# A two-layer transformer on one core: fewer maxima ahead of the scores in attention, and three reorderings at the ends of the token mixer

**Profile.** One profiled execution on the slowest core, in us unless ns is written; L12 is line 12 of the kernel. 1 busy time (PEld: TensorE's weight loads), 2 busy tenths in 40 slices (PEclk: granted clock), 3 DMA queues, 4 the chain that ended last, 5 costly groups with the idle time before them and its releaser, 6 DMA issues. The chain is left out here.

```text
span 1911.6 us, 27422 instructions
## 1 busy us (share of the span) xinstructions
PE 1585.8 (83%) x7934; PEld 975.2 (51%) x7935; DVE 1294.6 (68%) x2556; ACT 926.1 (48%) x1722; POOL 551.3 (29%) x589
## 2 busy tenths in 40 slices
PE   5859999999997799999975697699992799962980
PEld 3532333333333456666653454599992577751760
DVE  3748888888883258888887598566664688745332
ACT  3643777777775266666654115433331455522430
POOL 5530000000000113333322000466564777001736
PEclk9986999999998899999997798899996899975995
DMA  3542222321211000000001410255564344021785
GB/s 106 170 136 63 66 68 87 98 65 54 63 40 33 1 1 1 22 23 22 23 22 45 196 46 0 80 172 170 165 156 138 99 122 119 26 83 42 189 150 176
DMA packets 103666, 159.47 MB, mean 83 GB/s; under 512 B 17485, under 2 KB 82125, under 8 KB 102861
## 3 DMA queue, kind: packets, MB, share of 16 engines
q1 hardware_dynamic: 83214, 101.96, 16.0%
q0 software_dynamic: 19200, 52.45, 11.7%
q10 hardware_dynamic: 1152, 3.81, 0.6%
HBM read 101.15 MB, written 56.62 MB: 83 GB/s over the span
## 5 line engine op out<-in xcount | busy, mean ns | idle before, releaser
L639 DVE TENSOR_REDUCE arena<-ps 128x1 f32<-128x512 f32 x512 | 322.4, 684 | 65.4 <-PE ps L431 62.2
L589 ACT ACTIVATE arena<-ps 128x512 f32<-128x512 f32 x512 | 293.4, 598 | 105.1 <-PE ps L457 98.7
L1535 POOL DMA_INDIRECT arena<-z_dram,arena x208 | 200.3, 963 | 238.1 <-DVEq L93 137.0
L431 PE MATMUL ps<-arena 96*128 96x512 bf16 x512 | 188.9, 400 | 20.8 <-DMA arena<-split_dram 15.5
L457 PE MATMUL ps<-arena 99*128 99x512 bf16 x512 | 195.6, 387 | 0.2
L1786 PE MATMUL ps<-arena 128*128 128x128 f32 x1152 | 142.0, 276 | 0.0
L1876 POOL DMA_INDIRECT arena<-y_dram,arena x128 | 125.6, 982 | 44.1 <-issue 37.6
L467 PE MATMUL ps<-arena 128*32 128x512 f32 x1024 | 137.3, 608 | 0.7 <-ACT arena L589 0.3
L1786 PEld LDWEIGHTS ps<-arena 128*128 128x128 f32 x1152 | 136.0, 193 | 0.1
L1003 PE MATMUL ps<-arena 128*128 128x256 f32 x512 | 115.6, 384 | 12.6 <-ACT arena L1100 12.6
L1552 ACT ACTIVATE arena<-ps 128x512 f32<-128x512 f32 x104 | 62.3, 599 | 124.5 <-PE ps L1545 124.4
(11 more groups left out here) (262 smaller groups left out, 3098.9 us busy)
## 6 DMA issues: line engine op xcount, KB each, us to landing
y_dram<-arena SPq DMA_DIRECT2D x104, 256.0 KB, 2.3
arena<-split_dram SPq DMA_DIRECT2D x384, 64.0 KB, 2.3
split_dram<-arena SPq DMA_DIRECT2D x8, 1536.0 KB, 5.4
z_dram<-arena SPq DMA_DIRECT2D x16, 512.0 KB, 3.0
zT_dram<-arena SPq DMA_DIRECT2D x8, 512.0 KB
arena<-zT_dram SPq DMA_DIRECT2D x8, 512.0 KB, 7.6
arena<-in_w_gu SPq DMA_DIRECT2D x1, 4096.0 KB, 20.6
out<-arena SPq DMA_DIRECT2D x16, 256.0 KB, 2.5
```

The source lines that it names most:

```text
L431: pe.matmul(ps[:, i % 3, :], q6[0:SROWS, r, h, qt * P:(qt + 1) * P], k6[0:SROWS, r, h, :], start=True, stop=True).then_inc(s1_done, 1)
L589: act.activation(pT[:, kt % 2, h, :], ps[:, 3 + (g * 16 + c) % 3, :], ACT.Exp).then_inc(exp_done, 1)
L639: dve.tensor_reduce(nmax[:, qt, h:h + 1], ps[:, i % 3, :], AX.X, ALU.max, negate=True).then_inc(max_done, 1)
L1535: pool.indirect_dma_start(out=self.x[:, s, n, :], out_offset=None, in_=self.source, in_offset=bass.IndirectOffsetOnAxis(ap=self.d.tokens[: ...
```

**Timings so far.**

| what | value |
|---|---|
| time, median of 3 runs | 1909.79 us (1908.64 to 1910.27) |
| profiled execution, its own time | 1913.77 us |
| its span in the trace | 1911.6 us |
| busy share PE / DVE / ACT / POOL | 83% / 68% / 48% / 29% |
| attention of layer 0 in the trace | about 135 to 606 us |
| mixer in the trace | 606.7 to about 1070 us |
| mean granted TensorE clock | 0.914 of full speed |
| a 64 KB load of queries or keys, issue to landing | 2.3 us median |

**Computes.**

```python
# attention, per batch b and head h (S = 512)
scores = einsum("bqhd,bkhd->bhqk", q, k) / sqrt(DH)
attn = softmax(scores)                         # subtracts the maximum over k
ctx = einsum("bhqk,bkhd->bqhd", attn, v).reshape(B, S, D)
h = layer_norm(x + ctx @ out_proj_w.T + out_proj_b, g1, beta1)
h = layer_norm(h + relu(h @ w1.T + b1) @ w2.T + b2, g2, beta2)

# mixer: z = layernorm(h), each of k, v, r a product of a blend of z[t] and z[t-1]
def step((aa, bb, pp), (kt, vt)):              # over the 512 tokens
    p = maximum(pp, u + kt)
    y = (exp(pp - p) * aa + exp(u + kt - p) * vt) / (exp(pp - p) * bb + exp(u + kt - p))
    p2 = maximum(pp + wn, kt)                  # wn = -exp(w)
    aa, bb, pp = exp(pp + wn - p2) * aa + exp(kt - p2) * vt, exp(pp + wn - p2) * bb + exp(kt - p2), p2
h = h + (sigmoid(r) * y) @ Wo
```

**Change tried.** In attention the maxima run 26 products ahead of the scores and not 32, so `split`, `turn_maxima` and `keep_maxima` of the next group come later within a group: the transposes behind score product 10 (before: behind 3), the copy behind exponential 10 (before: 5). In the mixer the transpose of batch 0 goes behind the last `up` product of batch 1 (before: ahead of its fourth), and ScalarE's copy and blends of batch 0 go behind its relus; for the last batch the scans of `sums` go ahead of the residual of the batch before, the reciprocal and product that make `rT` are done in two halves of the tokens, and the last `out` starts on the first half.

```diff
-        AHEAD = 2
+        LEAD = 26
@@ pe_attn
             turn_maxima(0, 0, 0)
-            for n in range(8):
+            for n in range((LEAD - 16) // 2):
                 maxima(1, 1, n, 1)
@@ pe_attn, step
                     def look(first, end):
-
-                        if not last or u + AHEAD < PAIR:
-                            for i in range(first, end):
-                                maximum(g + AHEAD, u + AHEAD, i // 2, i % 2, pair * 2 + (u + AHEAD) // RING + 1)
+                        for j in range(g * 16 + LEAD + first, min(g * 16 + LEAD + end, GROUPS * 16)):
+                            n = j // 16
+                            maximum(n, n % PAIR, j % 16 // 2, j % 2, n // RING + 1)
+
@@
                     scores(g, u, 3, use)
                     if before:
                         turn_context(g - 1)
-                    if not (last and u == PAIR - 1):
-                        turn_maxima(g + 1, u + 1, g - NG if project else 0)
                     scores(g, u, 4, use)
@@
                     scores(g, u, 10, use)
+                    if not (last and u == PAIR - 1):
+                        turn_maxima(g + 1, u + 1, g - NG if project else 0)
                     look(9, 11)
@@ act_attn, step
-                        if c == 5 and not (last and u == PAIR - 1):
+                        if c == 10 and not (last and u == PAIR - 1):
                             keep_maxima(g + 1, u + 1, pair * 2 + (u - 1) // RING + 1)
@@ dve_attn
-            for g in range(AHEAD):
-                for n in range(16):
-                    maximum(g, n)
-                split(g, g, first=(g == 0))
+            for n in range(16):
+                maximum(0, n)
+            split(0, 0, first=True)
+            for n in range(LEAD - 16):
+                maximum(1, n)
@@ dve_attn, step
                     for n in range(16):
-                        if there:
-                            maximum(g + AHEAD, n)
+                        j = g * 16 + LEAD + n
+                        if j < GROUPS * 16:
+                            maximum(j // 16, j % 16)
+                            if j % 16 == 15:
+                                split(j // 16, j // 16 % PAIR)
...
-                    if there:
-                        split(g + AHEAD, u)
@@ pe_mixer, up
-                    if m == 3 and b >= 1:
+                    if m == 3 and b >= 2:
                         turn_4(b - 1)
...
                     mm.then_inc(ring_done, 1)
+                if b == 1:
+                    turn_4(0)
@@ pe_mixer, out
                 for t in range(TT):
+                    if b == B - 1 and t == 2:
+                        pe.wait_ge(r_ready, B + 1)
@@ act_mixer
-                if 1 <= i <= B:
+                if 2 <= i <= B:
                     keep_z4(i - 1)
                 for n in range(3):
                     next_relu()
-                    if 1 <= i <= B:
+                    if 2 <= i <= B:
                         premix(i - 1, n)
                 next_relu()
+                if i == 1:
+                    keep_z4(0)
+                    for n in range(3):
+                        premix(0, n)
@@ dve_mixer, gate
-                dve.reciprocal(rden, den).then_inc(gated, 1)
-                dve.wait_ge(gated, b + 1)
-                dve.wait_ge(sums4, b * 2 + 2)
-                if b >= 1:
-                    dve.wait_ge(wo_done, b * 2)
-                dve.tensor_tensor(rT, num, rden, ALU.mult).then_inc(r_ready, 1)
+                pieces = 1 if b < B - 1 else 2
+                for h in range(pieces):
+                    part = slice(h * S // pieces, (h + 1) * S // pieces)
+                    dve.reciprocal(rden[:, :, part], den[:, :, part]).then_inc(gated, 1)
+                    dve.wait_ge(gated, b + h + 1)
+                    dve.wait_ge(sums4, b * 2 + 2)
+                    if b >= 1:
+                        dve.wait_ge(wo_done, b * 2)
+                    dve.tensor_tensor(rT[:, :, part], num[:, :, part], rden[:, :, part], ALU.mult).then_inc(r_ready, 1)
@@ dve_mixer, the end
+            sums(B - 1)
             residual_4(B - 2)
-            sums(B - 1)
             fractions(B - 1)
             gate(B - 1)
```

More of the change, by code:

```diff
@@ L679, in step @@
                     g = pair * PAIR + u
-                    there = not last or u + AHEAD < PAIR
                     before = not (first and u == 0)
                     for n in range(16):
-                        if there:
-                            maximum(g + AHEAD, n)
+                        j = g * 16 + LEAD + n
[3 more added lines that the diff above has]
+                                split(j // 16, j // 16 % PAIR)
                         if n == 0 and (u > NG or not first):
```

**After the run.** Change in run time: -1.0%.

The changed kernel takes 1892.26 us (median of 4 runs, 1890.70 to 1892.55); the kernel before, run beside it, 1910.03 us. The ratio is 0.9895 with a 95% interval of 0.9883 to 0.9908: 17.8 us faster. The forecast was 1901.5 us, with a range of 1895 to 1911 us.

The account below looks back on a forecast made before the run. TensorE was taken as busy nearly all the time in steady attention, so only the ends could gain: 1909.8 - 3 + 3 - 3 - 5.5 = 1901.3 us. It predicted 1901.5 us, 8 in 10 between 1895 and 1911.

Parts of the forecast that it names:

- the steady part of attention: Attention's steady groups: TensorE has work nearly all the time, so the same products take the same time; only the ends gain.
- The start of attention: Ahead of the first scores: six fewer of the second group's 16 maxima at VectorE's pace save about 3.5 us.
- The steady groups: In 31 attention groups: later spread of the maxima costs 0.1 us a group, taken as plus 3 us.
- The bubble left by the split: In each attention group: a bubble that VectorE's split leaves today, subtracted from the waits; no separate size given.
- The price side: Each attention group: waits for the maxima's later transfers and of the context's transpose behind the copy, plus 3 us.
- The landing of the spread: Four transfers putting maxima under the queries: the next group's first score waits between nothing and 0.7 us for them.
- The tail of attention: End of attention: some 0.5 us of the start's saving comes back, as those maxima now sit beside scores.
- The mixer's second batch: Mixer, ahead of the first transpose: one more up product fits into TensorE's 7.95 us idle time, minus 3 us.
- The mixer's end: Scans fit VectorE's 8.36 us idle time; logits until 1052.5 bound the last output product's start: minus 5.5 us.
- the halves of the reciprocal: Mixer's end: halves let the last output product (5.88 us) overlap the second reciprocal, within the minus 5.5 us.
- late transfers: Attention, strongest way to the other side: spread 0.5 us or more too late every group, plus 15 us, so 1913 us.

**Why the prediction was wrong, and where it was right.**

The kernel became 17.8 us faster. In the profiles attention gave 8.4 us, with less waiting ahead of its first score, a first group that runs less at half clock, and shorter steady groups; the mixer gave 9.9 us, 8.4 us of it at its second batch and its end. The forecast had 0 and 8.5 us.

The step that failed is the one on the steady part of attention: TensorE has work nearly all the time there, so the same number of products takes the same time, and the later transfers of the maxima then cost 0.1 us in each group, 3 us in all. Measured, groups 1 to 27 took 3.9 us less where the forecast had 2.7 us more for them, which is 6.6 of the 8.4 us that attention gave beyond its forecast. The main cause of the gain beyond the forecast is the place of VectorE's split of the maxima into three bf16 parts. The first third of a group was bound by VectorE, which was busy 4.89 of its 5.43 us with reductions, the residual, the split and the context's division, and TensorE's weight loads for the maxima waited for its reductions (0.61 us at one of them). With the maxima 26 products ahead of the scores and not 32 the split falls into the second third, where VectorE has room; the first third takes 4.74 us, and the whole group 13.46 us and not 13.67 us. With only the transposes of the maxima and ScalarE's copy of them moved later in the group, and the split left where it was, the first third stayed 5.44 us, the group took 14.16 us, and the kernel was slower by a factor 1.0079 (1.0053 to 1.0105).

Point by point:

- **The start of attention** (forecast: six maxima fewer at VectorE's pace, 3.5 us). Right: 16 maxima took 9.18 us, 10 take 5.59 us, and the first score stands 3.6 us earlier in its stage.
- **What the first group does with it.** Not in the forecast. The granted clock was at 0.50 (1.2 GHz) while the maxima were made at VectorE's pace, and rose to 1.00 near 174.6 us before and 164.6 us after. The first group went from 16.11 to 13.46 us. Its length follows the time that its scores run at half clock: 10.8, 8.7 and 7.7 us in three profiles of kernels with 32 products of lead (the group: 16.1, 15.2 and 14.8 us), and 5.5, 5.4, 3.8 and 3.3 us in four with 26 (13.5, 13.4, 12.6 and 12.9 us). The means lie 2.3 us apart. That the earlier start of scores causes the earlier rise is the likely reading; no run separates it.
- **The steady groups** (forecast: plus 0.1 us each; the step that failed). Measured minus 0.20 us each. The bubble left by the split was named, but only as something to subtract from the waits; what a whole stretch bound by another engine gives when its load leaves was not worked out. The price side was seen rightly in kind but too small: the later transposes and copy cost 0.48 us in the later two thirds. The gain of the first third, 0.69 us, outweighs it.
- **The landing of the spread** (forecast: a wait between nothing and 0.7 us). The measured wait is nothing in the steady groups; ahead of groups 1 to 4 it is 0.78 us each and ahead of the last group 0.52 us, 3.6 us in all. The fourth transfer, 3 KB out of SBUF and into SBUF, landed within 1.77 us of the start of its issue, where the 64 KB loads take 2.3 us; with 2.3 us it would have been about 0.4 us late. It was also issued earlier than forecast: exponential 10 stands 8.36 us behind the group's first score and no longer 9.05 us, 0.69 us earlier where the forecast had 0.3 us. Page "DMA: Bandwidth & Descriptors" of the Trainium skill, section "Anatomy of one DMA — SWDGE (gpsimd) path", gives about 2.0 us fixed for a transfer issued from GpSimd; this queue is SyncE's and was a little faster. There is no room left: with the transposes and the copy one score later still, a group took 14.11 us, in 27 of them with a wait of 0.54 us for the copy.
- **The tail of attention** (forecast: 0.5 us back). It gave back 1.7 us. From the first score of the second last group to that of the last it took 13.16 us and no longer 11.07 us: six products for the maxima stand there now and none before, and 0.52 us is the last group's wait for its transfers. The split and the late transposes stand there too; no run takes these apart.
- **The mixer's second batch** (forecast: minus 3 us by one more product in TensorE's idle time). Right in size: 2.8 us. The idle time itself gave 1.2 us of it (7.95 to 6.79 us). A wait of 1.0 us ahead of the `down` products went, and the transposes, no longer right behind the idle time, took 1.03 us at a granted clock of 1.00 and not 1.97 us at 0.50; neither was in the forecast.
- **The middle of the mixer** (forecast: nothing). It gave 1.4 us: all four profiles with the mixer as before have a fall of the granted clock there, and none of the three with the changed mixer. TensorE's products there are the same; why the clock stays up is open.
- **The mixer's end** (forecast: minus 5.5 us, bound by the logits). Nearly right: 5.6 us, of which the earlier start of the last output product gave 4.8 us, and 0.8 us is luck, a matter of the clock that the forecast did not have: that product took 5.08 us at a mean granted clock of 0.72 and not 5.88 us at 0.63. The part ascribed to the halves of the reciprocal was wrong: undivided, the stretch took the same 37.87 us, since the logits end 1.1 us after the undivided product.

With only the attention part of the change the kernel was 9.2 us faster and with only the mixer part 9.0 us (ratios 0.9952 and 0.9953), and with both 17.8 us. The range was too narrow because it held the 8.5 us of the mixer and left attention at zero, with its upper side open for late transfers and hardly anything for a group that gets shorter.

**What to carry to other kernels.**

"TensorE is busy nearly all the time" is an average over a group; cut the group into stretches, and ask for each which engine has no room. Moving a side task from a stretch where its engine is full into one where it has room can pay even if nothing is removed (here 0.2 us in each group), and moving only the task that follows it can cost (here 0.5 us in each group). When a turned-around result has to come back by a transfer, take the landing from a transfer of that size and path: here 2.3 us would have meant a wait and 1.8 us meant none. And before a difference in a stretch that the change leaves alone is put down to chance, look for it in every profile of either kind.

**What the runs showed that was not expected.**

The half clock at the start of attention lasted until about 174 us in the three profiles with 16 maxima to make at VectorE's pace in the second group (granted clock in the window of 170 to 175 us: 0.54, 0.56 and 0.59), and ended by about 165 us in the four profiles with 10 of them. The first score of the changed kernel stands only 4.7 us earlier in the span than before, and the clock rises 10 us earlier. So six reductions fewer at the start went with 3.6 us less of waiting and about 2.3 us less in the group behind it.

The seven profiles also show the part that no one had asked for. In us, by what each kernel has of the change:

| attention | mixer | attention of layer 0 | whole mixer | its middle |
|---|---|---|---|---|
| before | before | 471.7 | 471.0 | 356.7 |
| changed | changed | 463.3 | 461.1 | 355.3 |
| changed | before | 462.9 | 469.7 | 356.5 |
| before | changed | 471.4 | 460.5 | 355.1 |
| transposes and copy moved alone | before | 485.2 | 472.0 | 356.8 |
| changed, transposes and copy one score later | before | 483.3 | 469.7 | 356.5 |
| changed | changed, one undivided reciprocal | 463.2 | 461.1 | 355.2 |

The middle runs from the first `down` product of the second batch to the residual of the second last. It is 1.4 us shorter wherever the mixer is changed, with the same products of TensorE in it. Over 240 to 250 us of it the mean granted clock is 0.99 with the mixer as before and 1.00 with it changed. So attention's 8.4 us and the mixer's 9.7 us (the means of the two kinds) come to 18.1 us, beside the 17.8 us measured.
